# Edge counting in a two-layer graph network: windows of 16 targets instead of 32, source one-hots of 400 columns instead of 800

## The chip, the core and the metric

One core of a Trainium2 chip runs the whole program in one launch. The metric is the time of the device in microseconds, the median over several executions.

## What is computed

The reference is two layers of a graph network over 3,125 nodes with 256 features and 100,000 edges, each layer with a graph part, a linear attention and a routed feed-forward network. The edges come as `src` and `dst`, sorted by `dst`. What matters here is the aggregation of the first graph part, which runs twice with the same edges:

```python
def _gnn_layer(x, row, col, W, b, g, beta):      # row = src, col = dst
    neigh = x[col]
    agg = jax.ops.segment_sum(neigh, row, num_segments=n)
    deg = jax.ops.segment_sum(jnp.ones((row.shape[0],), x.dtype), row, num_segments=n)
    deg = jnp.maximum(deg, 1.0)[:, None]
    h = (x + agg / deg) @ W.T + b
    ...
```

The sum over edges is a product with a matrix of counts: entry (d, s) is the number of edges from source s to target d.

## The kernel before

The kernel builds that matrix once, in `count_edges`, as `edge_counts` in DRAM (3,200 by 3,200, with the nodes padded to 25 tiles of 128), and `aggregate` reads it back in both layers as slabs for its products. The parts of the program around it are stages with barriers: `load_inputs` sets up the tables, `count_edges` counts, then come `aggregate` twice and everything else.

The edges lie in 784 chunks of 128, one edge on each partition (`NC` = 784). A **window** is a range of `CW` = 32 targets; there are `NCW` = 100. As the edges are sorted by target, a window's edges lie in a few consecutive chunks. `load_inputs` works out, for each window, its first chunk, its number of trips of `SPAN` = 10 chunks, and a running number of trips (`window_spans`, L302 to L342), with VectorE steps over one column for each window and one reduction over partitions on POOL (L239).

A source id is split into a block number `hi` (`HI` = 4 blocks, L455 to L457) and a place `lo` in the block (`LO` = 800). The key of an edge is target * 4 + hi, so 32 targets with 4 blocks give 128 keys, one for each partition of the result. For each window and trip:

- VectorE (`build`, L470 to L481): the sequencer reads the window's three numbers from `window_spans` into registers (L390 to L392), waits until TensorE has given back the buffer `k` (there are two), and issues `near`, the window's keys (L472); then ten one-hots of 800 columns, one for each chunk, from the node numbers and `lo` (L475); then one instruction for the one-hots of ten keys, 128 x 10 elements (L478), which signals TensorE.
- TensorE (`window` and `add`, L491 to L512) reads two of the numbers itself, clears two PSUM banks with a product of zeros (L505), and adds ten chunks in two products of 400 columns each (L496), as 800 columns don't fit into one bank. Two more small products close the banks (L510).
- ScalarE copies the 800 columns out of PSUM (L538), SP stores them into `edge_counts` (L560). ScalarE waits for the store of two windows earlier, and TensorE for the copy of two windows earlier.

The order is written out by hand: each engine has its own loop over the windows, two (`tiles`, L69 to L76) or, on TensorE and ScalarE, four (`per`) to an iteration, and semaphores join them. Beside this, POOL normalizes the rows (L435) and then clears other arrays in DRAM (L442, L446), and TensorE and ScalarE turn the normalized rows, one tile for every four windows (L515 to L518, L543 to L547).

Of the kernel before, what the change touches and what calls it, by code (L numbers as in the profile page):

```python
# [17 lines left out]
F32 = mybir.dt.float32  # L18
BF16 = mybir.dt.bfloat16
I32 = mybir.dt.int32  # L20
# [6 lines left out]
P = 128  # L27
# [13 lines left out]
MMN = 512  # L41
# [6 lines left out]
PAIR = 2  # L48
NPAIR = NC // PAIR
HALF = NT // 2  # L50
SPAN = 10
PART = 28
NPART = NC // PART
RING = 3
# [3 lines left out]
MGRP = 4  # L58
MG = PART // MGRP
RW = D + HD  # L60
CW = 32
NCW = NP // CW
HI = 4
LO = NP // HI
HALF_LO = LO // 2
assert GRP * ROWS == NC and NPART * PART == NC and PH <= P


def tiles(eng, n, step):  # L69

    with eng.Fori(0, n // 2) as i:
        step(i * 2, 0)
        step(i * 2 + 1, 1)
    if n % 2:
        step(n - 1, 0)
# [13 lines left out]
def tile_of(t, i):  # L89

    return t[:, ds(i, 1), 0:D].rearrange("p a d -> p (a d)")
# [7 lines left out]
class Program:  # L99


    def __init__(self, nc, io):
        self.nc, self.io, self.sems, self.shared = nc, io, [], None

    def sem(self, name):
        self.sems.append(self.nc.alloc_semaphore(name))
# [42 lines left out]
            self.shared = None  # L149

    def sb(self, ctx, name, shape, dt=F32):
        return ctx.enter_context(self.nc.sbuf_tensor(name, shape, dt))[(slice(None),) * len(shape)]

    def ps(self, ctx, name, shape, dt=F32):
        return ctx.enter_context(self.nc.psum_tensor(name, shape, dt))[(slice(None),) * len(shape)]
# [230 lines left out]
def load_spans(eng, table, w):  # L386

    span, _, b = table
    most = -(-NC // span)
    first = eng.value_load(b[0:1, 0, ds(w, 1)]).with_bounds(min_val=0, max_val=NC - 1)  # L390
    trips = eng.value_load(b[0:1, 1, ds(w, 1)]).with_bounds(min_val=1, max_val=most)
    off = eng.value_load(b[0:1, 2, ds(w, 1)], min_val=1, max_val=b.shape[2] * most)  # L392
    return first, trips, off
# [7 lines left out]
def count_edges(g, c, counts, cleared, sums, xT):  # L401
# [3 lines left out]
    nc = g.nc  # L405
    with ExitStack() as ctx:
        hi = g.sb(ctx, "source_hi", [P, NC])
        lo = g.sb(ctx, "source_lo", [P, NC + SPAN])
        key = g.sb(ctx, "row_key", [P, NC + SPAN])
        oh_key = g.sb(ctx, "onehot_key", [P, 2, P, SPAN], BF16)  # L410
        number = g.sb(ctx, "key_numbers", [P, P, SPAN], I16)
        near = g.sb(ctx, "window_key", [P, 2, SPAN], I16)
        oh_lo = g.sb(ctx, "onehot_lo", [P, 2, SPAN, LO], BF16)
        zero = g.sb(ctx, "zero_columns", [P, MMN], BF16)
        out = g.sb(ctx, "counts_out", [P, 2, 2, HALF_LO])
        blank = g.sb(ctx, "blank_rows", [P, PU, D])
        shift = g.sb(ctx, "window_shift", [P, NCW])
        acc = g.ps(ctx, "counts_acc", [P, 2, 2, MMN])
        cleared_s, blank_s = g.sem("rows_cleared"), g.sem("blank_ready")
        shift_in, link_s = g.sem("window_shift_in"), g.sem("count_chain")  # L420
        onehots, used, shifted = ([g.sem(f"count_{s}{k}") for k in range(2)]
# [1 line left out]
        summed, evac = g.sem("count_window_summed"), g.sem("count_window_read")  # L423
# [1 line left out]
        rows_st = g.sb(ctx, "count_rows_staged", [P, D])  # L425
        pt = g.ps(ctx, "count_rows_turn", [P, MMN])
        normed, staged, turned, kept = (g.sem(f"count_rows_{s}") for s in ("normed", "staged", "turned", "kept"))
        per = 4
        assert NCW == per * NT
        stored = [g.sem(f"counts_stored{k}") for k in range(2)]  # L430
        with nc.Block() as block:
# [18 lines left out]
            def _(v):  # L450
# [4 lines left out]
                link(nc.vector.tensor_scalar(hi, c.src, float(LO), None, ALU.is_ge))  # L455
                for k in range(2, HI):
                    link(nc.vector.scalar_tensor_tensor(out=hi, in0=c.src, scalar=float(k * LO), in1=hi,  # L457
                                                        op0=ALU.is_ge, op1=ALU.add))
                link(nc.vector.scalar_tensor_tensor(out=lo[:, 0:NC], in0=hi, scalar=-float(LO), in1=c.src,
                                                    op0=ALU.mult, op1=ALU.add))  # L460
                link(nc.vector.scalar_tensor_tensor(out=key[:, 0:NC], in0=c.dst[:, 0:NC], scalar=float(HI), in1=hi,
                                                    op0=ALU.mult, op1=ALU.add))
# [25 lines left out]
            @block.tensor  # L488
            def _(pe):
                pe.wait_ge(zeroed, 3)  # L490

                def add(k, seen):
                    pe.wait_ge(onehots[k], seen)
                    for j in range(SPAN):
                        for h in range(2):
                            mm = nc.tensor.matmul(acc[:, k, h, 0:HALF_LO], oh_key[:, k, :, j],  # L496
                                                  oh_lo[:, k, j, h * HALF_LO:(h + 1) * HALF_LO],
                                                  start=False, stop=False, skip_group_check=True)
                    mm.then_inc(used[k], 1)

                def window(w, k):
                    first, trips, off = load_spans(pe, c.spans[0], w)
                    pe.wait_ge(evac, w + 1)
                    for h in range(2):
                        nc.tensor.matmul(acc[:, k, h, 0:HALF_LO], zero[:, 0:P], zero[:, 0:HALF_LO], start=True,  # L505
                                         stop=False, skip_group_check=True)
                    with pe.Fori(0, trips) as i:
                        add(k, off + i)
                    for h in range(2):
                        mm = nc.tensor.matmul(acc[:, k, h, 0:1], zero[:, 0:P], zero[:, 0:1], start=False,  # L510
                                              stop=True, skip_group_check=True)
                    mm.then_inc(summed, 1)  # L512

                def flip(t):
                    pe.wait_ge(staged, t + 1)  # L515
                    pe.wait_ge(kept, t + 1)
                    for k in range(KT):
                        mm = nc.tensor.transpose(pt[:, k * P:(k + 1) * P], rows_st[:, k * P:(k + 1) * P], c.ident)  # L518
                    mm.then_inc(turned, 1)
                pe.sem_inc(turned, 1)  # L520
                with pe.Fori(0, NT) as i:
                    for k in range(per):
                        window(i * per + k, k % 2)
                        if k == 0:
                            flip(i)

            @block.scalar
            def _(act):
                act.sem_inc(kept, 1)
                act.dma_start(shift, g.io["c_shift"]).then_inc(shift_in, 16)  # L530
                act.sem_inc(evac, 2)
                for s in stored:
                    act.sem_inc(s, 16)

                def window(w, k):
                    act.wait_ge(summed, w + 1)
                    act.wait_ge(stored[k], (w - k) * 8 + 16)
                    nc.scalar.copy(out[:, k, :, :], acc[:, k, :, 0:HALF_LO]).then_inc(evac, 1)  # L538

                def stage(t):  # L540
                    act.wait_ge(normed, t + 1)
                    act.wait_ge(turned, t + 1)
                    nc.scalar.copy(rows_st, tile_of(c.xn, t)).then_inc(staged, 1)  # L543

                def keep(t):
                    act.wait_ge(turned, t + 2)
                    nc.scalar.copy(xT[:, :, ds(t * P, P)], pt[:, 0:D].rearrange("p (k n) -> p k n", k=KT)  # L547
                                   ).then_inc(kept, 1)
                with act.Fori(0, NT) as i:
                    stage(i)  # L550
                    for k in range(per):
                        window(i * per + k, k % 2)
                        if k == 0:
                            keep(i)

            @block.sync
            def _(sp):
                def window(w, k):
                    sp.wait_ge(evac, w + 3)
                    sp.dma_start(counts[ds(w * CW, CW), :].rearrange("d (h n) -> (d h) n", n=LO),  # L560
                                 out[:, k, :, :].rearrange("p a n -> p (a n)")).then_inc(stored[k], 16)
                tiles(sp, NCW, window)
                for s in stored:
                    sp.wait_ge(s, 16 * (NCW // 2) + 16)
# [2738 lines left out]
def build_program(nc, io, out):  # L3303
    g, c = Program(nc, io), Names()
# [11 lines left out]
    with ExitStack() as ctx:  # L3316
# [15 lines left out]
        c.part_table = g.sb(ctx, "part_table", [1, NPART], I32)  # L3332
        c.rel = g.sb(ctx, "target_in_part", [P, NC])
        c.row = g.sb(ctx, "table_row", [P, NC], I32)
        c.spans = [(SPAN, 2, g.sb(ctx, "window_spans", [1, 3, NCW], I32))]
        c.row_mean, c.row_rstd = (g.sb(ctx, f"row_{n}", [P, NT]) for n in ("mean", "rstd"))
        first_half = ctx.enter_context(ExitStack())
        slot = PART * RW
# [7 lines left out]
        with ExitStack() as own:  # L3346
            c.ones = g.sb(own, "ones_row", [P, NW])
            c.winedge = g.sb(own, "window_edges", [P, 1, 2, NCW])
            c.windows = [(CW, g.sb(own, "range_span", [P, 2, NCW]))]
            c.scr = g.sb(own, "range_scratch", [P, 4, NW])  # L3350
# [110 lines left out]
        with ExitStack() as own:  # L3461
# [15 lines left out]
            with ExitStack() as rows:  # L3477
                h = g.sb(rows, "h_att", [P, NT, RW])
# [22 lines left out]
def constants():  # L3501
# [8 lines left out]
    edge = np.zeros((1, 2, nw), f)  # L3510
    for k, w in enumerate((CW,)):
        edge[k, 0] = np.arange(nw) * w
# [54 lines left out]
```

## Time and profile before

| | |
|---|---|
| median of 3 runs | 3807.23 us (3806.04 to 3809.34) |
| profiled execution, first to last instruction (its span, the one time on record for it) | 4098.0 us |
| busy: TensorE, VectorE, ScalarE, POOL | 3118.7, 2064.2, 772.4, 1143.2 us |
| mean granted TensorE clock | 0.844 |
| first and last window key of the counting | 66.4 and 510.9 us |
| stores of counts | 100 of 400 KB |

The profile is of one execution on the chip. The profiled execution is 291 us longer than the median of the timed runs, so durations of the trace are set against its own span. Engines are named PE (TensorE), DVE (VectorE), ACT (ScalarE), POOL and SP; PEq, DVEq or SPq is the sequencer of an engine, which reads the program, handles registers, loops and loads of registers by itself, and hands the other instructions to the engine. Busy times leave out the sequencers. "issue" behind an idle time says that the engine waited for nothing that the profile shows.

### The profile page before, as it was taken

The page shows a single profiled execution, that of the slowest core. Times are in us where ns is not written, and L with a number is a line of the kernel's source. Part 1 is how long each engine was busy: PE and PEld are TensorE (multiplying, and loading weights), DVE is VectorE, ACT ScalarE, POOL GpSimd, SP SyncE. Part 2 cuts the span into 40 slices and gives each one's busy share as a digit, 9 for nine tenths or more (in the row PEclk, how much of TensorE's full clock was granted, in tenths as well). Part 3 has the DMA queues.
Part 4 walks back from the last instruction along what each step waited for, and adds up shares of the span by engine and source line. Part 5 has one row for each costly group of instructions (what it writes and reads, how often), then busy time and mean ns, then how long its engine had stood idle before and what let it go on. Part 6 is the DMA issues. An engine that isn't in the chain of part 4 may idle for free. (4 is left out here: it accounts for less than half of the span.)

```text
span 4098.0 us, 47338 instructions
## 1 busy us (share of the span) xinstructions
PE 3118.7 (76%) x13799; PEld 2350.2 (57%) x13800; DVE 2064.2 (50%) x5095; ACT 772.4 (19%) x1562; POOL 1143.2 (28%) x1204
## 2 busy tenths in 40 slices
PE   3899979979989645999939954667667676776596
PEld 2577768868877533888825533545445454553384
DVE  7999923323334450000056634666666666665144
ACT  0122212222222331233303310000000000003131
POOL 3700000000000024000040034666666666620304
PEclk8999989989999756999969975777767677776798
DMA  2722255534420014122133223344344443413123
GB/s 77 286 96 96 96 135 129 129 104 130 130 82 0 1 50 130 59 69 77 56 78 127 116 90 98 108 112 120 106 113 119 113 123 113 123 36 100 59 84 98
DMA packets 321692, 406.51 MB, mean 99 GB/s; under 512 B 42535, under 2 KB 261521, under 8 KB 318129
## 3 DMA queue, kind: packets, MB, share of 16 engines
q1 hardware_dynamic: 249536, 227.87, 17.8%
q0 software_dynamic: 55792, 159.24, 13.8%
q10 hardware_dynamic: 16256, 18.10, 1.4%
q8 instruction: 51, 0.84, 0.1%
q14 instruction: 57, 0.46, 0.0%
HBM read 282.57 MB, written 122.54 MB: 99 GB/s over the span
## 5 line engine op out<-in xcount | busy, mean ns | idle before, releaser
L496 PE MATMUL counts_acc<-onehot_lo,onehot_key 128*128 128x400 bf16 x2000 | 363.9, 338 | 48.8 <-DVE onehot_key L478 48.7
L2470 POOL DMA_INDIRECT relations_or_ring<-relation_rows,table_row x280 | 278.7, 995 | 426.9 <-SPq L2244 258.2
L475 DVE TENSOR_SCALAR onehot_lo<-node_ids,source_lo 128x800 bf16<-128x800 int16 x1000 | 357.9, 432 | 0.0
L496 PEld LDWEIGHTS counts_acc<-onehot_lo,onehot_key 128*128 128x128 bf16 x2000 | 268.4, 139 | 148.3 <-DVE onehot_key L478 88.1
L2610 PE MATMUL att_po<-att_near,att_onehotT 128*128 128x64 f32 x1568 | 242.4, 307 | 90.3 <-issue 83.2
L607 PE MATMUL agg_agg<-xn_or_ring,agg_slab 128*128 128x257 f32 x1250 | 278.8, 382 | 26.2 <-DMA agg_slab<-edge_counts 26.2
L607 PE MATMUL agg_agg<-x_gnn,agg_slab 128*128 128x257 f32 x1250 | 277.2, 381 | 19.5 <-DMA agg_slab<-edge_counts 19.5
L2470 POOL DMA_INDIRECT tables_or_ring<-relation_rows,table_row x252 | 249.0, 988 | 148.2 <-issue 72.9
L2470 POOL DMA_INDIRECT xn_or_ring<-relation_rows,table_row x252 | 251.1, 996 | 133.8 <-issue 71.7
L2610 PEld LDWEIGHTS att_po<-att_near,att_onehotT 128*128 128x128 f32 x1568 | 225.4, 222 | 99.8 <-issue 98.8
L607 PEld LDWEIGHTS agg_agg<-xn_or_ring,agg_slab 128*128 128x128 f32 x1250 | 238.7, 191 | 62.1 <-DMA agg_slab<-edge_counts 26.2
L607 PEld LDWEIGHTS agg_agg<-x_gnn,agg_slab 128*128 128x128 f32 x1250 | 237.6, 190 | 55.6 <-DMA agg_slab<-edge_counts 20.2
L2647 PE MATMUL att_acc<-relations_or_ring,mixing_or_onehot 128*128 128x264 f32 x560 | 189.6, 480 | 73.3 <-issue 69.8
L1238 DVE TENSOR_SCALAR ffn_xe<-ffn_pt,xn_or_ring 128x256 f32<-128x256 f32 x60 | 29.9, 540 | 421.0 <-PE ffn_pt L1199 421.0
L2647 PE MATMUL att_acc<-xn_or_ring,mixing_or_onehot 128*128 128x264 f32 x504 | 171.1, 479 | 70.5 <-issue 68.2
L1213 PE MATMUL ffn_ph<-ffn_xe,wide_w 128*128 128x256 f32 x960 | 216.0, 383 | 8.4 <-ACT ffn_h L1255 7.0
L1222 PE MATMUL ffn_py<-wide_w,ffn_h 128*128 128x256 f32 x960 | 215.5, 383 | 4.9 <-ACT ffn_h L1255 4.9
L2647 PE MATMUL att_acc<-tables_or_ring,mixing_or_onehot 128*128 128x264 f32 x504 | 166.2, 471 | 51.4 <-issue 48.6
L1213 PEld LDWEIGHTS ffn_ph<-ffn_xe,wide_w 128*128 128x128 f32 x960 | 183.4, 192 | 36.3 <-ACT ffn_h L1255 9.4
L731 POOL TENSOR_TENSOR x_residual<-x_residual,agg_z 128x256 f32 (+1 forms) x25 | 18.1, 724 | 661.8 <-issue 386.2
L1222 PEld LDWEIGHTS ffn_py<-wide_w,ffn_h 128*128 128x128 f32 x960 | 180.7, 191 | 34.1 <-issue 10.5
L641 DVE TENSOR_SCALAR agg_inv<-agg_agg 128x1 f32<-128x1 f32 x50 | 7.9, 158 | 378.8 <-PE agg_agg L607 378.8
(507 smaller groups left out, 5127.4 us busy)
## 6 DMA issues: line engine op xcount, KB each, us to landing
agg_slab<-edge_counts SPq DMA_DIRECT2D x50, 1600.0 KB, 8.0
edge_counts<-counts_out SPq DMA_DIRECT2D x100, 400.0 KB, 2.3
relation_rows<-tables_or_ring SPq DMA_DIRECT2D x25, 1056.0 KB, 3.9
att_targets<-targets SPq DMA_DIRECT2D x28, 896.0 KB
wide_w<-L_ffn_W ACTq DMA_DIRECT2D x14, 1024.0 KB, 7.1
expert_rows_in<-blank_rows POOLq DMA_DIRECT2D x34, 256.0 KB
expert_rows_out<-blank_rows POOLq DMA_DIRECT2D x33, 256.0 KB
ffn_xin<-expert_rows_in SPq DMA_DIRECT2D x31, 256.0 KB
```

The costliest lines, as they stand in the source:

```text
L475: nc.vector.tensor_scalar(oh_lo[:, k, j, :], c.nodes[:, 0:LO], lo[:, ds(at + j, 1)], None, ALU.is_equal)
L496: mm = nc.tensor.matmul(acc[:, k, h, 0:HALF_LO], oh_key[:, k, :, j], oh_lo[:, k, j, h * HALF_LO:(h + 1) * HALF_LO], start=False, stop=Fals ...
L607: mm = nc.tensor.matmul(pa[:, b, 0:D + 1], slab[:, b, k * P:(k + 1) * P], xn[:, k, 0:D + 1], start=(k == 0), stop=(k == NT - 1))
L641: link(nc.vector.tensor_scalar(inv[:, b, 0:1], pa[:, b, D:D + 1], 1.0, None, ALU.max))
L731: nc.gpsimd.tensor_tensor(tile_of(add_to, t), tile_of(add_to, t), z[:, b, :], ALU.add).then_inc(added, 1)
L1213: mm = nc.tensor.matmul(ph[:, m % 4, 0:UNIT], w1s[:, b, k, m * P:(m + 1) * P], xe[:, k, :], start=(k == 0), stop=(k == KT - 1))
L1222: mm = nc.tensor.matmul(py[:, s, 0:D], h[:, m, s * P:(s + 1) * P], w2s[:, b, m, :], start=(m == 0), stop=(m == mt - 1))
L1238: ins = nc.vector.tensor_scalar(xe[:, k, :], pt[:, k * UNIT:(k + 1) * UNIT], ln[0][:, k, ds(e, 1)], ln[1][:, k, ds(e, 1)], ALU.mult, ALU.add)
L2470: self.nc.gpsimd.indirect_dma_start(self.slots[p % RING][:, j, :], None, self.rows_of, bass.IndirectOffsetOnAxis(ap=self.c.row[:, n:n + 1] ...
L2610: mm = nc.tensor.matmul(po[:, j // bank, j % bank * sc:(j % bank + 1) * sc], ohT[:, j * P:(j + 1) * P], near[:, p % 2, :], start=True, sto ...
L2647: mm = nc.tensor.matmul(acc[:, 0:RW], oh[:, j, :], slots(p)[:, j, :], start=j == 0, stop=False)
```

## The change

A window is 16 targets (`CW`), so there are 200. The source is split into 8 blocks (`HI`) of 400 (`LO`), so that 16 targets with 8 blocks again make 128 keys. A trip is six chunks (`SPAN`). Each chunk then takes one one-hot of 400 columns on VectorE and one product of 400 columns in one PSUM bank; clearing and closing take one product each. The copy and the store have 400 columns, and the rows of a store are 1,600 bytes instead of 3,200. Eight windows make an iteration on TensorE and ScalarE. The table `window_spans` has 200 columns and is laid over the tile `target_in_part`, which `aggregate` writes for the first time.

```diff
-SPAN = 10
+SPAN = 6
...
-CW = 32
+CW = 16
 NCW = NP // CW
-HI = 4
+HI = 8
 LO = NP // HI
-HALF_LO = LO // 2
...
+    def over(self, other, name, shape, dt=F32):
+
+        return self.nc.alloc_sbuf_tensor_at(name, shape, dt, offset=self.at[other])[(slice(None),) * len(shape)]
...
-        out = g.sb(ctx, "counts_out", [P, 2, 2, HALF_LO])
+        out = g.sb(ctx, "counts_out", [P, 2, LO])
...
-        acc = g.ps(ctx, "counts_acc", [P, 2, 2, MMN])
+        acc = g.ps(ctx, "counts_acc", [P, 2, MMN])
...
-        per = 4
+        per = 8
         assert NCW == per * NT
...
                 def add(k, seen):
                     pe.wait_ge(onehots[k], seen)
                     for j in range(SPAN):
-                        for h in range(2):
-                            mm = nc.tensor.matmul(acc[:, k, h, 0:HALF_LO], oh_key[:, k, :, j],
-                                                  oh_lo[:, k, j, h * HALF_LO:(h + 1) * HALF_LO],
-                                                  start=False, stop=False, skip_group_check=True)
+                        mm = nc.tensor.matmul(acc[:, k, 0:LO], oh_key[:, k, :, j], oh_lo[:, k, j, :],
+                                              start=False, stop=False, skip_group_check=True)
                     mm.then_inc(used[k], 1)
...
-                    for h in range(2):
-                        nc.tensor.matmul(acc[:, k, h, 0:HALF_LO], zero[:, 0:P], zero[:, 0:HALF_LO], start=True,
-                                         stop=False, skip_group_check=True)
+                    nc.tensor.matmul(acc[:, k, 0:LO], zero[:, 0:P], zero[:, 0:LO], start=True,
+                                     stop=False, skip_group_check=True)
                     with pe.Fori(0, trips) as i:
                         add(k, off + i)
-                    for h in range(2):
-                        mm = nc.tensor.matmul(acc[:, k, h, 0:1], zero[:, 0:P], zero[:, 0:1], start=False,
-                                              stop=True, skip_group_check=True)
-                    mm.then_inc(summed, 1)
+                    nc.tensor.matmul(acc[:, k, 0:1], zero[:, 0:P], zero[:, 0:1], start=False,
+                                     stop=True, skip_group_check=True).then_inc(summed, 1)
...
-                    nc.scalar.copy(out[:, k, :, :], acc[:, k, :, 0:HALF_LO]).then_inc(evac, 1)
+                    nc.scalar.copy(out[:, k, :], acc[:, k, 0:LO]).then_inc(evac, 1)
...
                     sp.dma_start(counts[ds(w * CW, CW), :].rearrange("d (h n) -> (d h) n", n=LO),
-                                 out[:, k, :, :].rearrange("p a n -> p (a n)")).then_inc(stored[k], 16)
+                                 out[:, k, :]).then_inc(stored[k], 16)
...
-        c.spans = [(SPAN, 2, g.sb(ctx, "window_spans", [1, 3, NCW], I32))]
+        c.spans = [(SPAN, 2, g.over("target_in_part", "window_spans", [1, 3, NCW], I32))]
```

The head of a window on VectorE before, as its instructions stand in the program: TENSOR_LOAD reads one number of `window_spans` into a register, ISA and REGISTER_ALU are steps on registers or loops, and the last row is the first of ten one-hots.

```order
L390 TENSOR_LOAD window_spans
L391 ISA
L391 TENSOR_LOAD window_spans
L392 ISA
L392 TENSOR_LOAD window_spans
L392 ISA x2
L484 UNCONDITIONAL_BRANCH
L484 ISA
L472 ISA
L472 TENSOR_SCALAR window_key<-row_key,window_shift 128x10
L475 REGISTER_ALU
L475 TENSOR_SCALAR onehot_lo<-node_ids,source_lo 128x800
```

The same place in the changed kernel:

```order
L394 TENSOR_LOAD window_spans
L395 ISA
L395 TENSOR_LOAD window_spans
L396 ISA
L396 TENSOR_LOAD window_spans
L396 ISA x2
L488 UNCONDITIONAL_BRANCH
L488 ISA
L476 ISA
L476 TENSOR_SCALAR window_key<-row_key,window_shift 128x6
L479 REGISTER_ALU
L479 TENSOR_SCALAR onehot_lo<-node_ids,source_lo 128x400
```

The head is the same, step by step; six one-hots follow it in place of ten, and it stands in front of 200 windows instead of 100.

TensorE before, a window from its loads to its products:

```order
L391 ISA
L391 TENSOR_LOAD window_spans
L392 ISA
L392 TENSOR_LOAD window_spans
L392 ISA x2
L503 REGISTER_ALU
L505 MATMUL counts_acc<-zero_columns 128x400 x2
L507 UNCONDITIONAL_BRANCH
L507 ISA
L496 MATMUL counts_acc<-onehot_lo,onehot_key 128x400 x20
L507 REGISTER_ALU
L507 COMPARE_AND_BRANCH
```

And in the changed kernel:

```order
L395 ISA
L395 TENSOR_LOAD window_spans
L396 ISA
L396 TENSOR_LOAD window_spans
L396 ISA x2
L505 REGISTER_ALU
L506 MATMUL counts_acc<-zero_columns 128x400
L508 UNCONDITIONAL_BRANCH
L508 ISA
L499 MATMUL counts_acc<-onehot_lo,onehot_key 128x400 x6
L508 REGISTER_ALU
L508 COMPARE_AND_BRANCH
```

Here too the loads and the loop are the same, and one clearing and six products stand where two and twenty stood.

## Rows read from the trace of the kernel before

**Rows 1.** The page's costliest groups: busy us, mean ns | idle before, releaser.

```profile
L496 PE MATMUL counts_acc<-onehot_lo,onehot_key 128*128 128x400 bf16 x2000 | 363.9, 338 | 48.8 <-DVE onehot_key L478 48.7
L475 DVE TENSOR_SCALAR onehot_lo<-node_ids,source_lo 128x800 bf16<-128x800 int16 x1000 | 357.9, 432 | 0.0
```

**Rows 2.** Windows: length, busy us (instructions) by engine, granted clock, DMA share, GB/s.

```profile
115.00:160.00 45.00, 34.31 (x208) 25.41 (x207) 40.53 (x101) 7.76 (x12) 37.65 (x52) 1.00 1.01 380
205.00:250.00 45.00, 42.73 (x258) 31.61 (x259) 45.00 (x129) 10.15 (x16) 0.00 (x0) 1.00 0.25 100
```

**Rows 3.** Line L472, 205 to 515 us: count, ns min/median/max, first and last start; then all.

```profile
L472 DVE TENSOR_SCALAR window_key<-row_key,window_shift x73: 216/227/258, 205.0 to 510.9; 128x10 int16 x73
L472 DVE TENSOR_SCALAR window_key<-row_key,window_shift x100: 216/228/444, 66.4 to 510.9; 128x10 int16 x100
```

**Rows 4.** Timeline of VectorE, one window: start us, length us, instruction.

```profile
302.01 0.82 DVE L478 TENSOR_TENSOR onehot_key<-key_numbers,window_key 128x1280 bf16<-128x1280 int16 x1
302.75 0.23 DVE L472 TENSOR_SCALAR window_key<-row_key,window_shift 128x10 int16 x1
302.88 3.46 DVE L475 TENSOR_SCALAR onehot_lo<-node_ids,source_lo 128x800 bf16<-128x800 int16 x10
306.26 0.82 DVE L478 TENSOR_TENSOR onehot_key<-key_numbers,window_key 128x1280 bf16<-128x1280 int16 x1
306.99 0.23 DVE L472 TENSOR_SCALAR window_key<-row_key,window_shift 128x10 int16 x1
```

**Rows 5.** Sequencer of VectorE by line, 302 to 311 us: first and last start.

```profile
L472 DVEq FUSED_REGOPS  x2: 176/176/176, 302.3 to 306.5; - x2
L475 DVEq FUSED_REGOPS  x9: 57/57/64, 302.7 to 303.7; - x9
L484 DVEq FUSED_REGOPS  x3: 47/47/47, 302.2 to 310.7; - x3
L484 DVEq ALU_OP  x2: 40/40/40, 303.9 to 308.2; - x2
L484 DVEq MOVE  x2: 36/36/36, 306.0 to 310.6; - x2
L390 DVEq TENSOR_LOAD <-window_spans x1: 637/637/637, 304.1 to 304.1; - x1
L391 DVEq TENSOR_LOAD <-window_spans x1: 369/369/369, 304.9 to 304.9; - x1
L392 DVEq TENSOR_LOAD <-window_spans x1: 302/302/302, 305.4 to 305.4; - x1
```

**Rows 6.** Loads from window_spans, 205 to 515 us, then 115 to 165.

```profile
L390 DVEq TENSOR_LOAD <-window_spans x72: 553/588/762, 206.9 to 508.1; - x72
L391 DVEq TENSOR_LOAD <-window_spans x72: 298/310/407, 207.6 to 508.9; - x72
L392 DVEq TENSOR_LOAD <-window_spans x72: 298/303/306, 208.1 to 509.3; - x72
L391 PEldq TENSOR_LOAD <-window_spans x73: 297/308/847, 206.0 to 511.9; - x73
L392 PEldq TENSOR_LOAD <-window_spans x73: 300/714/834, 206.5 to 512.4; - x73
...
L390 DVEq TENSOR_LOAD <-window_spans x9: 897/943/1003, 115.3 to 159.9; - x9
L391 DVEq TENSOR_LOAD <-window_spans x9: 610/956/993, 116.3 to 161.0; - x9
L392 DVEq TENSOR_LOAD <-window_spans x9: 585/950/983, 117.4 to 162.1; - x9
```

**Rows 7.** The early stretch: idle before L472, 115 to 165; its starts; the first window.

```profile
  issue: 5.8, 7
...
L472 DVE TENSOR_SCALAR window_key<-row_key,window_shift x16: 221/236/361, 113.9 to 192.2; 128x10 int16 x16
...
66.37 0.23 DVE L472 TENSOR_SCALAR window_key<-row_key,window_shift 128x10 int16 x1 [2.65 <-issue]
```

**Rows 8.** TensorE, ScalarE and stores, one window; landing times 205 to 515 us.

```profile
L496 PE MATMUL counts_acc<-onehot_lo,onehot_key x20: 332/333/388, 302.9 to 306.2; 128*128 128x400 bf16 x20
L538 ACT COPY counts_out<-counts_acc x2: 827/827/827, 302.4 to 306.6; 128x800 f32<-128x800 f32 x2
...
L507 PEldq ALU_OP  x1: 32/32/32, 303.3 to 303.3; - x1
L507 PEldq FUSED_REGOPS  x1: 38/38/38, 305.6 to 305.6; - x1
...
L560 SPq DMA_DIRECT2D edge_counts<-counts_out x73: 332/333/338, 205.6 to 511.5; - x73
DMA to landing us min/median/max: 2.3/2.3/2.4
```

**Rows 9.** Timeline of the set-up: window tables, reduction, source blocks.

```profile
41.93 0.27 DVE L307 TENSOR_SCALAR range_scratch<-window_edges,chunk_most 112x100 f32<-112x100 f32 x1
42.59 0.68 DVE L314 SCALAR_TENSOR_TENSOR range_span<-range_scratch,step_of,range_span 112x100 f32<-112x100 f32 x2
51.82 0.93 POOL L239 PARTITION_ALL_REDUCE range_span<-range_span  x1 [49.92 <-DVE range_scratch L317]
53.02 0.20 DVE L323 TENSOR_SCALAR range_scratch<-range_scratch 1x100 f32<-1x100 f32 x1
58.85 1.99 DVE L457 SCALAR_TENSOR_TENSOR source_hi<-src_f,source_hi 128x784 f32<-128x784 f32 x2
```

**Rows 10.** Timeline of the end of counting.

```profile
515.31 3.60 PE L496 MATMUL counts_acc<-onehot_lo,onehot_key 128*128 128x400 bf16 x20 [0.26 <-DVE onehot_key L478]
518.99 0.82 ACT L538 COPY counts_out<-counts_acc 128x800 f32<-128x800 f32 x1 [3.34 <-PE counts_acc L510]
```

## What the change should do to the time

> **What bounds the kernel now.** I read the page's costliest groups first, then the windows table, then the timeline of VectorE (DVE) in one turn of the counting loop, then the steps of its sequencer (DVEq), one line of the program after the other.
>
> The groups [rows 1] say that counting is dear: 1,000 one-hots of 800 columns on VectorE and 2,000 products of 400 columns on TensorE. 1,000 one-hots are 100 windows of ten, so today each window takes one trip of its inner loop. In the windows table [rows 2] VectorE is busy for all 45 us between 205 and 250, while TensorE has 42.73 us at a granted clock of 1.00 (2.4 GHz): VectorE sets the pace and TensorE is close behind. 73 window keys start between 205.0 and 510.9 us [rows 3], so a window takes 305.9 / 72 = 4.25 us.
>
> The timeline [rows 4] splits one window: 0.13 us from the window key's start to the first one-hot, (306.26 - 302.88) / 10 = 0.338 us a one-hot, and 0.73 us for the key's one-hot. That is all of 4.24 us; the engine never stands still.
>
> What the reader must see is that the sequencer which feeds VectorE is nearly as full. Its rows over two windows [rows 5]: the register step of L472 starts at 302.3, ten one-hots are handed over by 303.7 (nine register steps from 302.7, so 0.13 us each), the inner loop ends at 303.9, three loads of the window's numbers start at 304.1, 304.9 and 305.4, and the next inner loop is set up at 306.0. Three set-ups of that loop run from 302.2 to 310.7: 8.5 us for two windows. Only one stretch of it is waiting: set up at 306.0 to 306.1, the next step of L472 at 306.5, where it took 0.1 before; so about 0.35 us. The sequencer's own turn is (8.5 - 0.35) / 2 = 4.07 us of 4.25. It works ahead of the engine, so today it is hidden, by 0.18 us a window.
>
> Where that cover failed is in the trace too. While POOL clears rows in DRAM, 115 to 160 us [rows 2], the three loads take 0.94, 0.96 and 0.95 us instead of 0.59, 0.31 and 0.30 [rows 6], VectorE's window key waits seven times for "issue", and 16 windows start between 113.9 and 192.2 us [rows 7]: 78.3 / 15 = 5.22 us each. There the sequencer is the bound already. The first window shows the same with all else idle: 2.65 us of "issue" before its key [rows 7].
>
> **The change, part by part.** Windows go from 100 to 200, chunks a window from ten to six, columns from 800 to 400. The sorted targets of the inputs, counted, put four chunks or fewer of 128 edges under 23 of the 200 new windows, five under 162 and six under 15, so each still takes one trip: 1,200 one-hots and 1,200 products.
>
> *One-hots.* Of 0.338 us, 0.13 is what the ten-column window key costs as well, so 790 columns cost 0.208 and 400 cost 0.105: 0.235 us. Bounds: 0.17 (all by columns) to 0.338 (none). *Key one-hot*, 768 instead of 1,280 elements: 0.44 (all by elements) to 0.50 (0.13 fixed); I take 0.47. The engine's work a window is 0.13 + 6 x 0.235 + 0.47 = 2.01 us, 402 us for 200, against 425 today: by the engine alone a gain of 23.
>
> *The sequencer's turn.* Nothing in it shrinks with columns. Four one-hots fewer save 4 x 0.13 = 0.53: 4.07 - 0.53 = 3.54 us, and it is now paid 200 times: 708 us. That is above the engine's 2.01, so the cover is gone and the turn is the pace. Bounds: 3.24, with all three loads at the shortest 0.30 [rows 6], to 4.07, if the one-hots saved nothing. During the clearing I take today's 5.22 less 0.53 = 4.69: 78.3 us hold 16.7 windows instead of 22.1, and the missing 5.4 cost 5.4 x 3.54 = 19 us. Counting takes 727 us. Today it takes from 66.4 to 510.9 [rows 3] plus one window, 448.7. **Difference: +278 us.**
>
> The loads are the largest single item of the turn, and the row gives 1.20 us for three [rows 6]. The Trainium skill ("Runtime: NRT & Kernel Launch", Instruction fetch mechanics) puts a register load at about 200 ns, though from HBM; an estimate by it makes three cost 0.6, the turn 2.94 and the whole about 3,965 us. The measured 1.20 decides here.
>
> *TensorE.* Twenty products start over 3.3 us [rows 8], so 0.17 each; six products, one clearing and one closing product are 1.3 us, or 2.6 at half the clock. Its own sequencer hands a window over in 0.4 us and needs 303.3 to 305.6 = 2.3 us for loads and loop [rows 8], with some 0.2 for the clearing and the wait: 2.9 us, under 3.54. The double buffer gives two turns, 7.1 us, for what it returns. It costs nothing unless its turn passes 3.54.
>
> *ScalarE, stores.* 200 copies of 400 columns, between half of 0.83 us [rows 8] and all of it, fit into 3.54. A store lands in 2.3 us [rows 8]; its rows shrink from 3,200 to 1,600 bytes, and ScalarE asks for it two windows later: hidden until it takes 5 us. SP issues 200 stores at 0.33 us: nothing queues behind them.
>
> *Setting up.* Four more comparisons for eight source blocks at 1.0 us [rows 9], +4.0. The 28 window-table steps with 200 instead of 100 columns are 0.27 to 0.34 us today [rows 9]; doubled outright they cost +8.9, not at all 0; I take 0.1 each, +2.8, as much of a 100-column step is fixed cost (the ten-column window key takes 0.23 us). The 18 steps behind them, 0.20 each, +1.8; the reduction on POOL (0.93) up to +0.9; the smaller key-number copy -0.3. Together +9. *The end:* the last 20 products and copy (3.60 and 0.82 us [rows 10]) shrink, -3. The table laid over `target_in_part` is read before that tile is first written, in the next block: no wait.
>
> **Sum:** 278 + 9 - 3 = +284 us on the profiled execution, whose span of 4098.0 us would become 4382. The median of the runs shown is 3807.23, or 0.929 of that span, and the trace does not say where the other 291 us lie. Scaled alike, 284 becomes 264 (4071); unscaled it is 4091. I take 4080, because this stage is paced by engine and sequencer steps that look alike in every window.
>
> **Rivals.** *B, the engine decides.* If in the timed runs the sequencer's turn were well below its rows, VectorE's 2.01 us would pace: 402 us, some 15 more while POOL clears (today 5.22 - 4.25 in each of 15 windows), +6 for start and end: about 423 + 6 - 449 = -20 us, 3787 us, faster. For it: the timed runs are 291 us shorter than the profiled one, and control steps may hold part of that. It decides below (449 - 6 - 15) / 200 = 2.1 us a turn, 40% under the 3.54 of the rows. Against it: the 2.65 us of issue with everything idle [rows 7] and the early stretch, where engine time is idle for the sequencer. The Trainium skill ("Advanced Engine Details and Errata", Sequencer Loop) says that other engine instructions can be read and queued while control instructions execute; by that rule alone the turn would be covered. The trace agrees that it works ahead [rows 5]; but over 200 turns the slower of the two sets the pace.
>
> *C, TensorE's turn decides.* Its loads take 0.31 and 0.71 us, up to 0.85 [rows 6]; if the wait for the one-hots and the loads fell in a row with the products, at the lower clock level, its turn would be 4.0 us: 200 x 0.46 = +92, 4172 us. For it: its register steps sit between products today and are hidden by 3.3 us of them. Against: the sum is 2.9. It decides from 3.54.
>
> *D, more trips.* Were windows to need a second trip, each would cost what handing over six one-hots does, 1.6 - 0.5 = 1.1 us [rows 5]; the counted chunks exclude it, so it has no chance of its own.
>
> **How the numbers follow.** Forecast 0.84, B 0.08, C 0.08. A measurement of this kernel tells a change of about 0.2% (8 us) from none. The forecast's low end: a turn of 3.24 scaled by 0.929 is 3.01, 602 + 19 - 449 + 6 = +178, about 3,985; a little more than that for control steps that hold more than their share of the 291 us gives 3,950. Its high end: a turn of 3.8 adds 52, 4,135; with a part of C 4,150. B falls below that range, most of C above. All of the forecast and of C is slower by over 0.2%: 0.92; B gives 0.06 faster and 0.02 the same.
>
> **What would show it.** Right: VectorE busy some 60% between 250 and 700 us where it is 100% now, its window key waiting for "issue" in nearly every window; window keys 3.4 to 3.7 us apart; one-hots 0.235 us apart; loads still 0.6, 0.3 and 0.3 us; TensorE under half busy, waiting for the key's one-hot; counting over near 800 us. Wrong: window keys about 2 us apart (B); VectorE's L476 waiting for TensorE's products (C); a count of one-hots above 1,200 (D).

## The result, and the profile after

The changed kernel takes 4067.89 us (median of 4 runs, 4066.39 to 4071.02), the kernel before 3806.89: slower, ratio 1.0683, 95% interval 1.0667 to 1.0698, or 261 us. The prediction was 4080, in 3950 to 4150.

The first profiled execution of the kernel before was some 290 us longer than its timed runs, most of it in the attention stage of the second layer; profiled again (experiment e4) that kernel's span is 3804.7 us, and it is this trace that the changed kernel's is compared with below, for times that span stages.

Three starts are compared: the first and the last window key on VectorE, and the last fill before the next stage. The fill in the trace of the kernel before, profiled again (timeline: start us, length us):

```profile
519.38 5.45 POOL L3373 MEMSET x_gnn<- 128x6425 f32 x1 [321.88 <-POOLq L431]
```

Its window keys (count, ns min/median/max, first and last start us):

```profile
L472 DVE TENSOR_SCALAR window_key<-row_key,window_shift x100: 214/219/478, 66.1 to 507.5; 128x10 int16 x100
```

The same fill in the changed kernel:

```profile
778.00 5.45 POOL L3372 MEMSET x_gnn<- 128x6425 f32 x1 [583.62 <-POOLq L435]
```

The window keys of the changed kernel, all of them and those from 200 to 760 us:

```profile
L476 DVE TENSOR_SCALAR window_key<-row_key,window_shift x200: 231/233/422, 75.8 to 770.8; 128x6 int16 x100
...
L476 DVE TENSOR_SCALAR window_key<-row_key,window_shift x165: 231/232/235, 201.7 to 757.3; 128x6 int16 x165
```

Its one-hots, all of them, and VectorE's loads of the window's numbers from 200 to 760 us:

```profile
L479 DVE TENSOR_SCALAR onehot_lo<-node_ids,source_lo x1200: 303/318/658, 75.9 to 772.1; 128x400 bf16<-128x400 int16 x172
...
L394 DVEq TENSOR_LOAD <-window_spans x166: 301/310/591, 199.8 to 758.9; - x166
L395 DVEq TENSOR_LOAD <-window_spans x166: 297/308/586, 200.3 to 759.6; - x166
L396 DVEq TENSOR_LOAD <-window_spans x166: 298/302/589, 200.7 to 760.0; - x166
```

The reader is to see three stretches. The first window key starts at 75.8 instead of 66.1 us: 9.7 us more of setting up. From the first to the last key it is 695.0 instead of 441.4 us: +253.6. From the last key to the fill of the next stage it is 7.2 instead of 11.9: -4.7. Together +258.6, and the spans differ by 260.0: the counting stage, with its set-up and its end, holds the whole change but for 1.4 us. There are 1,200 one-hots, so every window takes one trip.

What the windows are made of, in the quiet part. The timeline of VectorE after (what ends an idle time stands in brackets):

```profile
399.90 0.23 DVE L476 TENSOR_SCALAR window_key<-row_key,window_shift 128x6 int16 x1 [1.17 <-issue]
400.04 1.49 DVE L479 TENSOR_SCALAR onehot_lo<-node_ids,source_lo 128x400 bf16<-128x400 int16 x6
401.44 0.55 DVE L482 TENSOR_TENSOR onehot_key<-key_numbers,window_key 128x768 bf16<-128x768 int16 x1
403.66 0.23 DVE L476 TENSOR_SCALAR window_key<-row_key,window_shift 128x6 int16 x1 [1.67 <-issue]
403.80 1.48 DVE L479 TENSOR_SCALAR onehot_lo<-node_ids,source_lo 128x400 bf16<-128x400 int16 x6
405.20 0.55 DVE L482 TENSOR_TENSOR onehot_key<-key_numbers,window_key 128x768 bf16<-128x768 int16 x1
406.73 0.23 DVE L476 TENSOR_SCALAR window_key<-row_key,window_shift 128x6 int16 x1 [0.98 <-issue]
```

Where a window key followed the last instruction at once [rows 4], each now waits 1.0 to 1.7 us for "issue", that is for its own sequencer. The engine's work is as costed: six one-hots from 400.04 to 401.44, 0.233 us each, the key one-hot after 0.14 + 1.40 us. The windows table after says the same (columns as in [rows 2]):

```profile
400.00:500.00 100.00, 63.67 (x245) 29.66 (x243) 61.84 (x239) 17.22 (x37) 0.00 (x0) 0.72 0.16 59
```

VectorE is busy 61.84 of 100 us where it was 45.00 of 45 [rows 2]. TensorE now stands still between its groups of six products, its granted clock in this stretch is 0.72 on the mean, so partly at each of its two levels, 1.2 and 2.4 GHz, and a product takes 332 to 541 ns. VectorE is not held up by that, as the waits of the stage show (who waited for whom: total us, times, longest), 205 to 765 us:

```profile
PEld counts_acc L499 <- DVE onehot_key L482: 225.3, 165, 2.1
DVE window_key L476 <- issue: 215.6, 166, 1.7
PE counts_acc L499 <- DVE onehot_key L482: 166.8, 160, 1.9
```

TensorE waits for VectorE's one-hots in each of 165 windows, and VectorE for its sequencer; VectorE waits for TensorE nowhere in this stretch.

### The profile page after: what moved, and what is told of

It reads as the page before. It is cut to its first block and busy times, and to the rows that moved or that the text cites. A ratio compares the mean times of both kernels' runs of the same rounds, so it can differ in the third digit from the quotient of the medians.

```text
span 4064.7 us, 49642 instructions
## 1 busy us (share of the span) xinstructions
PE 3032.2 (75%) x12999; PEld 2202.1 (54%) x13000; DVE 2059.3 (51%) x5499; ACT 791.8 (19%) x1662; POOL 1135.8 (28%) x1204
## 5 line engine op out<-in xcount | busy, mean ns | idle before, releaser
L499 PEld LDWEIGHTS counts_acc<-onehot_lo,onehot_key 128*128 128x128 bf16 x1200 | 148.2, 140 | 394.6 <-DVE onehot_key L482 290.3
L479 DVE TENSOR_SCALAR onehot_lo<-node_ids,source_lo 128x400 bf16<-128x400 int16 x1200 | 303.7, 323 | 0.0
L2609 PE MATMUL att_po<-att_near,att_onehotT 128*128 128x64 f32 x1568 | 229.0, 306 | 27.9 <-issue 21.8
L2609 PEld LDWEIGHTS att_po<-att_near,att_onehotT 128*128 128x128 f32 x1568 | 215.9, 220 | 39.4 <-issue 38.6
L537 ACT COPY counts_out<-counts_acc 128x400 f32<-128x400 f32 x200 | 98.5, 492 | 587.2 <-PE counts_acc L510 587.2
L2105 PE MATMUL tab_po<-relations_or_ring,tables_or_ring 128*128 128x512 f32 (+1 forms) x500 | 187.0, 529 | 0.0
L476 DVE TENSOR_SCALAR window_key<-row_key,window_shift 128x6 int16 x200 | 47.4, 237 | 274.4 <-issue 274.4
```

The lines of the kernel that those rows point to most:

```text
L476: nc.vector.tensor_scalar(near[:, k, :], key[:, ds(at, SPAN)], shift[:, ds(w, 1)], None, ALU.add).then_inc(shifted[k], 1)
L479: nc.vector.tensor_scalar(oh_lo[:, k, j, :], c.nodes[:, 0:LO], lo[:, ds(at + j, 1)], None, ALU.is_equal)
L499: mm = nc.tensor.matmul(acc[:, k, 0:LO], oh_key[:, k, :, j], oh_lo[:, k, j, :], start=False, stop=False, skip_group_check=True)
L537: nc.scalar.copy(out[:, k, :], acc[:, k, 0:LO]).then_inc(evac, 1)
L2105: mm = nc.tensor.matmul(po[:, at % depth, 0:w], stT[:, t % 2, k, :], wt[:, k, n * MMN:n * MMN + w], start=(k == 0), stop=(k == KT - 1))
L2609: mm = nc.tensor.matmul(po[:, j // bank, j % bank * sc:(j % bank + 1) * sc], ohT[:, j * P:(j + 1) * P], near[:, p % 2, :], start=True, sto ...
```

## The experiments

The theory (S): the turn of VectorE's sequencer, 3.39 us a window, sets the pace. Its rivals: TensorE's turn with its own loads and its low clock (T), and the engine time of the one-hots (E). All six timed variants below are set against runs of the kernel before on the same chip.

**e1: only VectorE's turn is shortened.** The kernel takes one trip for granted, which holds for these inputs: two of the three loads and the inner loop go.

```diff
-                def window(w, k):
-                    first, trips, off = load_spans(v, c.spans[0], w)
-                    with v.Fori(0, trips) as i:
-                        build(w, k, (first + i * SPAN).with_bounds(min_val=0, max_val=NC - 1), off + i)
-                tiles(v, NCW, window)
+                def window(w, k, seen):
+                    first = v.value_load(c.spans[0][2][0:1, 0, ds(w, 1)]).with_bounds(min_val=0, max_val=NC - 1)
+                    build(w, k, first, seen)
+                with v.Fori(0, NCW // 2) as i:
+                    window(i * 2, 0, i + 1)
+                    window(i * 2 + 1, 1, i + 1)
```

> Changed kernel, but VectorE's loop reads only the first chunk of a window; the number of trips is taken as one and the running number from the loop index, as these inputs have it, so two register loads and the inner loop go. TensorE keeps its loads. Theory S (VectorE's sequencer sets the pace, 3.39 us a window against 2.0 us of engine work): the turn loses about 1.4 us, window keys come 2.3 to 2.5 us apart, then held by TensorE's own turn, and the time falls by about 190 us, to 3850 to 3890. Rival T (TensorE's turn or its low clock sets the pace): no change, 4068 within 10. Rival E (the one-hots' engine time sets the pace): no change, 4068.

Measured: 3819.13 us, 1.0032 (1.002 to 1.0045) of the kernel before: 249 us of the 261 are back, for two loads and a loop. That is more than was expected, because TensorE's turn held it up less. The window keys from 200 to 480 us, and the busy time from 240 to 440 (columns as in [rows 2]):

```profile
L476 DVE TENSOR_SCALAR window_key<-row_key,window_shift x135: 217/231/235, 200.7 to 479.5; 128x6 int16 x135
...
240.00:440.00 200.00, 140.23 (x792) 85.44 (x792) 195.04 (x771) 55.14 (x121) 0.00 (x0) 1.00 0.26 99
```

The waits from 220 to 460 us:

```profile
PEld counts_acc L507 <- ACT counts_out L538: 56.2, 57, 1.4
DVE window_key L476 <- PE counts_acc L500: 5.8, 14, 0.5
```

A window takes (479.5 - 200.7) / 134 = 2.08 us. VectorE is busy for 195 of 200 us, so its own work is nearly the whole of that; it waits for TensorE for 5.8 us of 240, and TensorE a little for ScalarE's copy.

**e2: only TensorE's turn is shortened.** Its `window` reads nothing; the running number comes from the loop index.

```diff
-                def window(w, k):
-                    first, trips, off = load_spans(pe, c.spans[0], w)
+                def window(w, k, seen):
...
-                    with pe.Fori(0, trips) as i:
-                        add(k, off + i)
+                    add(k, seen)
...
-                        window(i * per + k, k % 2)
+                        window(i * per + k, k % 2, i * (per // 2) + (k // 2 + 1))
```

> Changed kernel, but TensorE's loop reads nothing: one trip, running number from the loop index. VectorE is as in the changed kernel. Theory S: TensorE waits longer for the one-hots, the time stays at 4068 within 8. Rival T: its turn loses about 1.5 us a window, so the time falls by 150 us or more, below 3920.

Measured: 4068.25 us (1.068, 1.0662 to 1.0698), the changed kernel's time. T falls as far as TensorE's loads and loop go; its lower clock is left to e3.

**e3: 200 windows, but one-hots of 800 columns.** Four source blocks again, two products a chunk, 64 of the 128 keys stored. Two places of its edit against the changed kernel; the others put the buffers, the products and the copy back as they stand in the kernel before, and store 64 rows:

```diff
...
-HI = 8
+HI = 4
...
-        "c_shift": np.broadcast_to(-float(P) * np.arange(NCW, dtype=f), (P, NCW)).copy(),
+        "c_shift": np.broadcast_to(-float(CW * HI) * np.arange(NCW, dtype=f), (P, NCW)).copy(),
...
```

> Changed kernel with 200 windows of 16 targets and spans of six chunks, but 4 source blocks of 800 columns as before: one-hots of 800 columns and two products a chunk; only 64 of the 128 keys are stored. Theory S: columns are hidden behind the sequencer's turn, 3.39 us against 2.65 us of engine work, so the time is 4068 within 20, though VectorE works 126 us more. Rival E: 1,200 one-hots cost 0.105 us more each, 4190. Rival T: 1,200 more products of 0.17 us or more, 4270 and up.

Measured: 4055.32 us (1.0649, 1.0631 to 1.0667). The window keys from 200 to 480 us:

```profile
L477 DVE TENSOR_SCALAR window_key<-row_key,window_shift x86: 231/232/235, 201.7 to 479.5; 128x6 int16 x86
```

The busy time from 240 to 440 us, in this run and then in the changed kernel:

```profile
240.00:440.00 200.00, 163.21 (x993) 104.08 (x992) 166.28 (x490) 55.41 (x77) 0.00 (x0) 1.00 0.29 62
...
240.00:440.00 200.00, 129.28 (x482) 59.97 (x483) 122.80 (x470) 33.44 (x72) 0.00 (x0) 0.70 0.16 60
```

VectorE does more work, 166 of 200 us instead of 123, TensorE twice the products, and the windows still come (479.5 - 201.7) / 85 = 3.27 us apart. Twice the columns cost nothing, so columns are not what the change loses or gains by; E falls. TensorE's granted clock is 1.00 here instead of 0.70, and a window is shorter by only 0.12 us, so the lower clock does not set the pace either. The 13 us below the changed kernel are in part the set-up (first key at 71.7 instead of 75.8 us, as four source blocks need four comparisons fewer), in part that turn shorter by 0.12 us, whose cause stays open.

**e4: the kernel before, profiled again.**

> The kernel before, unchanged, profiled again, to see where the first profiled execution lost 291 us against its timed runs. If the counting stage was affected, its window keys now end clearly before 510.9 us and the changed kernel's counting lies some 20 us or more further behind than the 255 us of the two traces. If not, counting ends at 511 us as before, the span is 3800 to 3810, and a later stage is some 290 us shorter.

Measured: span 3804.7 us, one time of 3806.38. Counting is as in the first trace within 3.4 us (last key 507.5 instead of 510.9). What differs most is the attention stage, here by 28 instructions of one line of it, in the first trace and in this one:

```profile
L2785 DVE TENSOR_TENSOR att_less<-att_scores,att_greatest x28: 391/391/393, 2535.1 to 3659.2; 128x224 f32<-128x224 f32 x28
```

```profile
L2785 DVE TENSOR_TENSOR att_less<-att_scores,att_greatest x28: 391/392/434, 2462.3 to 3417.2; 128x224 f32<-128x224 f32 x28
```

1124 us from the first to the last of them there, 955 here: 169 of the 293 us by which the two spans differ. Ahead of the first of them lie 73 (2535.1 against 2462.3), of which 3.4 by the end of counting, and behind the last the other 51.

**e5: both turns shortened** (the edits of e1 and e2 together).

> Changed kernel with both loops shortened as in the two runs before: VectorE reads only the first chunk, TensorE nothing, one trip a window. Theory S: the turn is now below the engine's work, so VectorE's 2.01 us a window sets the pace, unless the way over ScalarE's copy and the store does, on which TensorE waited with 56 us between 220 and 460 us when VectorE alone was shortened: window keys 2.0 to 2.2 us apart, 3780 to 3810 us, at best 27 us under the kernel before. Rival T: far below that, as TensorE's turn was the larger one, under 3770.

Measured: 3804.52 us, 0.9986 (0.9977 to 0.9995) of the kernel before. The window keys from 200 to 480 us and the busy time from 240 to 440:

```profile
L476 DVE TENSOR_SCALAR window_key<-row_key,window_shift x141: 224/295/393, 199.8 to 479.9; 128x6 int16 x141
```

And the busy time:

```profile
240.00:440.00 200.00, 144.27 (x824) 88.87 (x824) 200.00 (x802) 56.87 (x125) 0.00 (x0) 1.00 0.27 102
```

(479.9 - 199.8) / 140 = 2.00 us a window, VectorE busy for all of 200 us: the engine's 2.01 us, as the prediction summed it. This is rival B of the prediction, made true by an edit, and it is worth 263 us against the change and 6 against the kernel before. One reason that it isn't worth more is the stretch in which POOL clears: there 27 window keys start from 114.6 to 191.8 us, 77.2 / 26 = 2.97 us apart, and ScalarE waits for the stores of the counts. The wait from 115 to 190 us, and the landing times of the stores from 115 to 165:

```profile
ACT counts_out L536 <- DMA edge_counts<-counts_out: 58.3, 22, 6.0
...
DMA to landing us min/median/max: 2.6/7.8/8.3
```

**e6: the kernel before with both turns shortened.**

> The kernel before, with the same shortening of both loops: VectorE reads only the first chunk of a window, TensorE nothing, one trip. Theory S: outside the stretch in which POOL clears rows the engine sets the pace already, 4.25 us a window, so nothing changes there; in that stretch (15 windows of 5.22 us) up to 0.97 us a window comes back: 3792 to 3806 us. If register loads cost time by themselves, hidden or not, 100 windows would give back 1.4 us each: 3670.

Measured: 3802.23 us, 0.9981 (0.9972 to 0.999). In the quiet part the keys come (488.9 - 203.9) / 67 = 4.25 us apart, as before [rows 3]; while POOL clears, they come (191.1 - 114.7) / 18 = 4.24 apart instead of 5.22 [rows 7]:

```profile
L472 DVE TENSOR_SCALAR window_key<-row_key,window_shift x68: 225/292/433, 203.9 to 488.9; 128x10 int16 x68
...
L472 DVE TENSOR_SCALAR window_key<-row_key,window_shift x19: 228/239/254, 114.7 to 191.1; 128x10 int16 x19
```

The second of these is not like for like: from 115 to 160 us DMA moved 226 GB/s in this execution and 380 in the kernel before [rows 2], so a part of the 0.98 us can come from the lighter traffic.

The same edit that gives the changed kernel 263 us gives the kernel before 8: a sequencer's turn costs only where it is longer than the engine's work. And with both turns short, the finer windows (e5, 3804.52 us) are no faster than the wide ones (3802.23 us).

**e7: one register load more.** VectorE reads the first chunk a second time and takes the window key's address from it.

```diff
-                def build(w, k, at, seen):
+                def build(w, k, at, also, seen):
...
-                    nc.vector.tensor_scalar(near[:, k, :], key[:, ds(at, SPAN)], shift[:, ds(w, 1)], None,
+                    nc.vector.tensor_scalar(near[:, k, :], key[:, ds(also, SPAN)], shift[:, ds(w, 1)], None,
...
                     first, trips, off = load_spans(v, c.spans[0], w)
+                    again = v.value_load(c.spans[0][2][0:1, 0, ds(w, 1)]).with_bounds(min_val=0, max_val=NC - 1)
...
-                        build(w, k, (first + i * SPAN).with_bounds(min_val=0, max_val=NC - 1), off + i)
+                        build(w, k, (first + i * SPAN).with_bounds(min_val=0, max_val=NC - 1),
+                              (again + i * SPAN).with_bounds(min_val=0, max_val=NC - 1), off + i)
```

> Changed kernel with one more register load a window on VectorE: the first chunk is read twice, and the window key uses the second one. Theory S: each window's turn is longer by one load, 0.31 us and some 0.07 around it, with up to 0.1 for two additions: 200 x 0.38 to 0.48, so 4144 to 4164 us. Rivals T and E: hidden, 4068 within 8.

Measured: 4156.58 us (1.0913, 1.0896 to 1.093), 89 us above the changed kernel: 0.44 us on the mean for each of 200 loads with what belongs to it. The load itself is 0.30 us (L488, median, from 200 to 480 us):

```profile
L394 DVEq TENSOR_LOAD <-window_spans x74: 300/310/557, 201.0 to 478.5; - x74
L488 DVEq TENSOR_LOAD <-window_spans x73: 298/301/308, 202.7 to 476.1; - x73
```

## Why the prediction was right, and where it was off

*The bound.* VectorE's sequencer as the next limit, read from [rows 5] and from the early stretch [rows 7], is what e1, e2, e5 and e7 show: taking from its turn gives time back until the engine's work is the longer one, adding a load of 0.30 us to it costs 0.44 us a window, and a shorter turn on TensorE does nothing.

*The engine's work.* 0.235 us a one-hot and 2.01 us a window were costed; the trace after has 0.233, and e5, where VectorE is busy without a gap, 2.00.

*The turn: the term that was mis-sized.* 3.54 us was forecast; in the quiet part the keys start from 201.7 to 757.3 us, 165 of them: 3.39. The step that failed is the one that kept the loads at 0.59, 0.31 and 0.30 us: the first load's median fell to 0.31 (its mean from 0.62 to 0.36, while the means of the other two rose from 0.32 and 0.30 to 0.35 and 0.37). Summed over all loads from 200 to 480 us and divided by the windows, the three took 1.25 us before and 1.08 after, so 0.17 less, close to the 0.15 by which the turn came out shorter; why the loads got shorter stays open. In 200 windows 0.15 us is 30, and counting, forecast at 727 us, took 695.0 from the first to the last key and one window, 698. While POOL clears, 4.69 us was forecast and (192.0 - 114.1) / 17 = 4.58 measured:

```profile
L476 DVE TENSOR_SCALAR window_key<-row_key,window_shift x18: 232/233/402, 114.1 to 192.0; 128x6 int16 x18
```

*The median.* The sum of +284 stood against a span of 4098.0 us, and the prediction shaded it to +273, as it couldn't place 291 us of that span. Experiment e4 places all but some 3 of them outside the stage, so no scaling was called for; it took back part of the over-estimated turn by chance, and 4080 lies nearer to 4068 than the unscaled 4091 by that luck. Unscaled, with the turn as measured, the prediction's own sum is 200 x 3.39 + 20 - 449 + 6 = +255, against +261.

*The small terms.* Set-up +9 forecast, +9.7 measured; the end -3, measured -4.7. TensorE, ScalarE and stores at nothing: right in the changed kernel, with three sizes off. TensorE was expected under half busy and is 64 of 100 us busy, as its products are longer at the lower level. Its turn was costed at 2.9 us, and in e1, with TensorE's loop as it was, windows come 2.08 us apart. A store was to be hidden up to 5 us; while POOL clears, stores of the changed kernel land in 7.7 us (median, 115 to 165 us), and VectorE still waits for "issue" alone.

*Rival B and the high end.* The 423 us of rival B hold the 6 us for start and end already, and they are added once more: by its own terms it is 402 + 15 + 6 - 449 = -26 us, 3781 instead of 3787. In e5 its condition holds and the time is 3804.52 us, in part as the stores hold the windows up while POOL clears: (2.97 - 2.00) x 26 = 25 us there, where B allows 15. At the high end, 52 us on 4080 are 4132, not 4135.

*Loads and queue.* For a register load the Trainium skill ("Runtime: NRT & Kernel Launch", Instruction fetch mechanics) has about 200 ns. The loads here never took under 0.29 us, and one with its register steps costs 0.44 us (e7), so the measured price decides. By the Trainium skill ("Advanced Engine Details and Errata", Sequencer Loop) engine instructions can be queued while control instructions execute. The trace of e5 agrees, where the shorter turn is hidden entirely and VectorE is busy for 200 of 200 us; in the changed kernel the turn is longer than the work and no queue hides it.

## What to carry to other kernels

Where a loop's bounds and addresses come from memory, price the sequencer's turn beside the engine's work, from the first and last starts of its rows, before the loop is made finer: halving the work of a turn pays only as long as the work stays above the turn. Here 0.18 us a window of cover were left, and doubling the number of turns cost 254 us where the engine gained some 20. If finer windows are wanted, the numbers must come cheaper first: by arithmetic on the loop index, as in e5, which holds only where each window is known to take one trip, or by one load for several windows, which was not tried. Here even that did not make the finer windows pay (e5 against e6). And one span of a profiled execution that differs from the timed runs should be placed by stage before it is used to scale anything.

## What was not expected of the hardware

A load of one number into a register has no one price. In quiet stretches the medians of a line run from 0.30 to 0.71 us, on VectorE and TensorE; while DMA moved 380 GB/s [rows 2] they were 0.94 to 0.96 us on VectorE [rows 6]. The first load of a window took 0.59 us when VectorE was always busy [rows 6], 0.31 in the changed kernel, and 0.50 in e3, where the engine had more to do. What makes it fast or slow was not tried.
